# State at the half of the sequence from a weighted sum over time, with TensorE fed zeros until data arrive

## The edit

The state at the end of the first half is h = a^T h0 + sum over t of a^(T-1-t) B u_t. After the change TensorE forms V = sum over t of u_t times a^(T-1-t), a matrix of 1024 inputs by 1024 states with time as the contraction (16 steps of 128 tokens, 2 halves of 512 states, 8 blocks of 128 inputs: 256 matmuls of 128x128 by 128x512, the number that it had for B u). VectorE multiplies each bank of V by B elementwise and adds up, and 8 matmuls with a column of ones sum over the partitions. The table of powers is built on the chip: ScalarE takes ln|a| of a row that is broadcast to all partitions and then exp(k ln|a|) in 32 pieces; VectorE clamps each and gives it the sign. The 32 scans of the first half go away. The input of the first half comes by time instead of by feature, in pieces; B comes in two halves of 1 MB in bf16 after or between them. Three pieces of input come unconverted and are cast on VectorE, as one of B and one of u did before. TensorE starts with 22 matmuls of zeros. Blocks 0 and 1 of the own chunk 0 stand ahead of the sum over partitions. The loads from `u_own` chunk 0 on keep their order in the queue.

```diff
+PTOP = 1e34
+WARM = 22
+RAW = 3
+U_PIECES = [(0, 3, 4), (0, 4, 6), (0, 6, 8), (0, 8, 12), (0, 12, 16), (1, 0, 8), (1, 8, 16)]
...
-    u_pre = dt("u_pre", [NCH, 128, KC * CH], F32, "ExternalInput")
+    u_pre = dt("u_pre", [2, 128, NT * 512], F32, "ExternalInput")
+    arow = dt("arow", [1, D], F32, "ExternalInput")
+    kcol = dt("kcol", [128, NT + 1], F32, "ExternalInput")
...
-    bmt = dt("bmt", [KC, 128, D], F32, "ExternalInput")
+    bmt = dt("bmt", [2, 128, KC * 512], F32, "ExternalInput")
...
+    upre = [at(16 * h, NT * 512, BF16) for h in range(2)]
+    pw = [at(176 + 2 * j if j < NT - 1 else 32, D, BF16) for j in range(NT)]
+    es = [at(34 + 2 * h, 512, F32) for h in range(2)]
+    et = [at(38 + 2 * h, 512, F32) for h in range(2)]
+    lna = at(42, D, F32)
+    u_raw = [at(46 + 2 * i, 512, F32) for i in range(RAW)]
+    zeros = at(160, 640, BF16)
+    kcol_sb, lnc, ones = at(55, NT + 1, F32), at(55.25, KC, F32), at(55.5, 1, BF16)
+    eb = [at(53 + h, 512, BF16) for h in range(2)]
...
-    u_first = [at(8 * g, KC * CH, BF16) for g in range(NCH)]
-    u_slot = [at(136, KC * CH, BF16), at(144, KC * CH, BF16), at(128, KC * CH, BF16)]
-    uT = u_first + [u_slot[1], u_slot[0], u_slot[2], u_slot[1]]
+    uT = [at(kb, KC * CH, BF16) for kb in (144, 136, 128, 144)]
...
+    def adds_by(k):
+        return k - (1 if k >= 4 else 0)
...
-        sp.dma_start(b_raw, bmt[0]).then_inc(s_braw, 16)
+        sp.dma_start(kcol_sb, kcol).then_inc(s_kcol, 16)
+        sp.dma_start(lna[:, 0:512], arow[:, 0:512].to_broadcast([128, 512])).then_inc(s_arow[0], 16)
+        sp.dma_start(lna[:, 512:1024], arow[:, 512:1024].to_broadcast([128, 512])).then_inc(s_arow[1], 16)
+        sp.dma_start(u_raw[2], u_pre[0][:, 1024:1536]).then_inc(s_raw[2], 16)
...
-        sp.wait_ge(s_bu, blk(2, KC - 1))
+        sp.wait_ge(s_v, 10)
         sp.dma_start(gam, grow.to_broadcast([128, D])).then_inc(s_gb, 16)
         sp.dma_start(bet, brow.to_broadcast([128, D])).then_inc(s_gb, 16)
+        sp.wait_ge(s_bu, 1)
...
+    def load_bmt(g, h):
+        g.dma_start(bmt_s[:, h * KC * 512:(h + 1) * KC * 512], bmt[h]).then_inc(s_bmt[h], 16)
+
+    def load_upre(g, i):
+        h, lo, hi = U_PIECES[i]
+        g.dma_start(upre[h][:, lo * 512:hi * 512], u_pre[h][:, lo * 512:hi * 512]).then_inc(s_upre[i], 16)
...
-        for k in range(1, 4):
-            load_pair(g, 0, k, s_u0)
-        for n in range(1, 4):
-            load_bmt(g, n)
-        for k in range(4):
-            load_pair(g, 1, k, s_u1)
-        for n in range(4, KC):
-            load_bmt(g, n)
-        for i in range(2, NCH + 1):
-            load_uT(g, i)
+        for i in range(5):
+            load_upre(g, i)
+        load_bmt(g, 0)
+        load_upre(g, 5)
+        load_upre(g, 6)
+        load_bmt(g, 1)
+        load_uT(g, 0)
         g.dma_start(dmt_s, dmt).then_inc(s_dmt, 16)
         g.dma_start(cmt_s, cmt).then_inc(s_cmt, 16)
-        load_uT(g, NCH + 1)
+        load_uT(g, 1)
         g.dma_start(wq_s, wq).then_inc(s_wq, 16)
         g.dma_start(keys_s, keyspad).then_inc(s_keys, 16)
         g.dma_start(id_b[:], identm).then_inc(s_id, 16)
-        load_uT(g, NCH + 2)
-        g.wait_ge(s_u0[0], 1)
...
+    bmt_blk = lambda kc, n: bmt_s[:, kc // 4 * KC * 512 + n * 512 + kc % 4 * 128: kc // 4 * KC * 512 + n * 512 + (kc % 4 + 1) * 128]
+
+
+    def pe_warm(t):
+        t.wait_ge(s_zero, 1)
+        for k in range(WARM):
+            t.matmul(ps[7][:], zeros[:, 0:128], zeros[:, 128:640], start=True, stop=True)
+
+
+    def pe_v_part(t, g, b, j):
+        m = t.matmul(ps[b][:], upre[g][:, j * 512 + b % 4 * 128: j * 512 + (b % 4 + 1) * 128],
+                     pw[j][:, b // 4 * 512:(b // 4 + 1) * 512], start=(j == 0), stop=(j == NT - 1))
+        if j == NT - 1:
+            m.then_inc(s_v, 1)
+
+
+    def pe_v(t):
+        for j in range(NT - 4):
+            if j < RAW:
+                t.wait_ge(s_ucast, j + 1)
+            else:
+                for i in range(5):
+                    if U_PIECES[i][1] == j:
+                        t.wait_ge(s_upre[i], 16)
+            for nh in range(2):
+                t.wait_ge(s_pw, 2 * j + nh + 1)
+                for b in range(4 * nh, 4 * nh + 4):
+                    pe_v_part(t, 0, b, j)
+        t.wait_ge(s_upre[4], 16)
+        t.wait_ge(s_pw, 2 * NT)
+        for b in range(8):
+            for j in range(NT - 4, NT):
+                pe_v_part(t, 0, b, j)
+        for b in range(8):
+            t.wait_ge(s_em, b + 1)
+            for j in range(NT):
+                if b == 0 and j % 8 == 0:
+                    t.wait_ge(s_upre[5 + j // 8], 16)
+                pe_v_part(t, 1, b, j)
+
+
+    def pe_hpre(t):
+        for n in range(KC):
+            if n == 0:
+                t.wait_ge(s_es, adds_by(15))
+            m = t.matmul(ps[7][:, n:n + 1], eb[n // 4][:, n % 4 * 128:(n % 4 + 1) * 128], ones, start=True, stop=True)
+        m.then_inc(s_hpre, 1)
+
+    own_bank = lambda c, n: ps[n] if c == 0 else ps[n % 2]
+
+    def pe_own_bu(t, c, n):
+        if c > 0:
+            t.wait_ge(s_scan, blk(c, n) - 2)
+        elif n == 7:
+            t.wait_ge(s_init2, 1)
...
+        pe_warm(t)
+        pe_v(t)
+        for n in range(2):
+            pe_own_bu(t, 0, n)
+        pe_hpre(t)
+        for n in range(2, KC):
...
+    def act_lna(sc, h):
+        a = lna[:, h * 512:(h + 1) * 512]
+        sc.wait_ge(s_arow[h], 16)
+        sc.activation(a, a, AF.Exp).then_inc(s_lna, 1)
+        sc.wait_ge(s_lna, 4 * h + 1)
+        sc.activation(a, a, AF.Ln, bias=1.0).then_inc(s_lna, 1)
+        sc.wait_ge(s_lna, 4 * h + 2)
+        sc.activation(a, a, AF.Ln).then_inc(s_lna, 1)
+
+    def act_pw(sc, j, h):
+        if j == 0:
+            sc.wait_ge(s_kcol, 16)
+            sc.wait_ge(s_lna, 4 * h + 4)
+        sc.activation(pw[j][:, h * 512:(h + 1) * 512], lna[:, h * 512:(h + 1) * 512], AF.Exp,
+                      scale=kcol_sb[:, j:j + 1]).then_inc(s_pexp, 1)
...
-        sc.dma_start(u_raw, u_pre[0][:, 0:2 * CH]).then_inc(s_uraw, 16)
+        for i in range(2):
+            sc.dma_start(u_raw[i], u_pre[0][:, i * 512:(i + 1) * 512]).then_inc(s_raw[i], 16)
+        sc.wait_ge(s_ones, 1)
+        sc.activation(spa[:, 0:1], ones, AF.Exp).then_inc(s_softplus, 1)
+        for h in range(2):
+            act_lna(sc, h)
+            if h == 0:
+                act_pw(sc, 0, 0)
+        act_pw(sc, 0, 1)
+        for j in range(1, 4):
+            act_pw(sc, j, 0)
+            act_pw(sc, j, 1)
         sc.wait_ge(s_vec, 64)
+        sc.wait_ge(s_softplus, 1)
         sc.activation(spa[:], a_fm[:], AF.Exp).then_inc(s_softplus, 1)
         sc.wait_ge(s_softplus, 2)
-        sc.activation(spa[:], spa[:], AF.Ln).then_inc(s_softplus, 1)
+        sc.activation(spa[:], spa[:], AF.Ln, bias=1.0).then_inc(s_softplus, 1)
+        sc.wait_ge(s_softplus, 3)
+        sc.activation(lnc, spa[:], AF.Ln).then_inc(s_softplus, 1)
+        for j in range(4, 6):
+            act_pw(sc, j, 0)
+            act_pw(sc, j, 1)
+        sc.wait_ge(s_apow, 1)
+        sc.activation(lnc, lnc, AF.Exp).then_inc(s_apow, 1)
+        for j in range(6, NT):
+            act_pw(sc, j, 0)
+            act_pw(sc, j, 1)
...
+    def dve_lna(v, h):
+        a = lna[:, h * 512:(h + 1) * 512]
+        v.wait_ge(s_lna, 4 * h + 3)
+        v.tensor_scalar(a, a, -1e4, None, ALU.max).then_inc(s_lna, 1)
+
+    def dve_pw(v, j, h):
+        a = pw[j][:, h * 512:(h + 1) * 512]
+        if j == 0 and h == 0:
+            v.wait_ge(s_kcol, 16)
+        v.wait_ge(s_pexp, 2 * j + h + 1)
+        v.tensor_scalar(a, a, PTOP, kcol_sb[:, NT:NT + 1], ALU.min, ALU.mult).then_inc(s_pw, 1)
+
+    def dve_ucast(v, j):
+        v.wait_ge(s_raw[j], 16)
+        v.tensor_copy(upre[0][:, j * 512:(j + 1) * 512], u_raw[j]).then_inc(s_ucast, 1)
+
+
+    def dve_e(v, g, b):
+        k = 8 * g + b
+        h = b // 4
+        r = b % 4 + 4 * g
+        w = bmt_s[:, g * KC * 512:(g + 1) * KC * 512].rearrange("p (n c) -> p n c", n=KC)[:, 4 * h:4 * h + 4, b % 4 * 128:(b % 4 + 1) * 128]
+        v.wait_ge(s_v, k + 1)
+        if b == 0:
+            v.wait_ge(s_bmt[g], 16)
+        if r > 0 and k >= 3:
+            v.wait_ge(s_es, adds_by(k - 2))
+        dst = es[h] if r == 0 else et[k % 2]
+        v.tensor_tensor(dst.rearrange("p (n c) -> p n c", n=4), ps[b][:].rearrange("p (n c) -> p n c", n=4), w,
+                        ALU.mult).then_inc(s_em, 1)
+        if r > 0:
+            v.wait_ge(s_em, k + 1)
+            if r > 1:
+                v.wait_ge(s_es, adds_by(k - 1))
+            v.tensor_tensor(eb[h] if r == 7 else es[h], es[h], et[k % 2], ALU.add).then_inc(s_es, 1)
...
-        v.wait_ge(s_braw, 16)
-        v.tensor_copy(bmt_s[:, 0:D], b_raw).then_inc(s_bmt[0], 1)
-        v.wait_ge(s_uraw, 16)
-        v.tensor_copy(uT[0][:, 0:2 * CH], u_raw).then_inc(s_u0[0], 1)
-        v.wait_ge(s_softplus, 1)
-        v.tensor_scalar(spa[:], spa[:], 1.0, None, ALU.add).then_inc(s_softplus, 1)
```

(157 more changed lines are left out.)

## The computation

```python
a = -jax.nn.softplus(A_diag)                        # 1024 states, |a| near ln 2, always negative
bu = jnp.einsum('bld,nd->lbn', u, Bmat)             # 1024 x 1024
def step(x, bu_t):
    x = a * x + bu_t
    return (x, x)
_, xs = jax.lax.scan(step, x_init, bu)              # over 4096 tokens
y = jnp.einsum('lbn,on->blo', xs, Cmat) + jnp.einsum('bld,od->blo', u, Dmat)
# exact GELU, LayerNorm, clamp, x = LayerNorm(x + y), then
sim = ...            # q = x Wq, product keys, two top-8, softmax
w = silu((x @ de[idx]) * softmax(scores));  experts = sum w * ue[idx]
dense = silu(x @ Wup.T) @ Wdown.T
x = LayerNorm(x + dense + experts)
```

## The kernel as it stood

| | before |
|---|---|
| time, median of 3 runs | 1180.67 us (1180.11 to 1181.37) |
| the profiled execution, span of its slowest core | 1179.9 us |
| spans of the 8 cores in it | 1173.8 to 1179.9 us |
| TensorE busy | 1145.6 us (97%) |
| VectorE, ScalarE, GpSimd busy | 997.3, 585.0, 237.3 us |
| the chain that ended last | PE 92%, ACT 3%, issue 2%, DMA 1%, POOL 1%, DVE 1% |
| HBM read, written | 141.90 MB, 16.78 MB |

### One profiled run, no edit

One profiled execution on the slowest core, in us unless ns is written; L12 is line 12 of the kernel. 1 busy time (PEld: TensorE's weight loads), 2 busy tenths in 40 slices (PEclk: granted clock), 3 DMA queues, 4 the chain that ended last, 5 costly groups with the idle time before them and its releaser, 6 DMA issues.

```text
span 1179.9 us, 16278 instructions; the slowest of 8 cores (1173.8 to 1179.9 us)
## 1 busy us (share of the span) xinstructions
PE 1145.6 (97%) x5346; PEld 522.1 (44%) x5440; DVE 997.3 (85%) x1034; ACT 585.0 (50%) x630; POOL 237.3 (20%) x348
## 2 busy tenths in 40 slices
PE   4999999999999999999999999999999999999997
PEld 1444444444444444444444444444444444444443
DVE  2775589989999999999999797978879797979774
ACT  0002577798675464535344343525352435658572
POOL 5001333257100001130000111100000130737350
PEclk9999999999999999999999999999999999999999
DMA  9999232267942217887132558913136696233123
GB/s 145 170 180 169 76 106 73 90 156 197 183 109 45 81 36 135 159 131 148 36 89 63 101 101 121 202 32 81 36 83 97 125 151 127 54 90 99 45 90 116
DMA packets 117874, 127.60 MB, mean 108 GB/s; under 512 B 73120, under 2 KB 73248, under 8 KB 116640
## 3 DMA queue, kind: packets, MB, share of 16 engines
q0 software_dynamic: 23472, 54.18, 27.7%
q1 hardware_dynamic: 94032, 71.60, 24.1%
q10 hardware_dynamic: 288, 0.79, 0.2%
HBM read 141.90 MB, written 16.78 MB: 134 GB/s over the span
## 4 chain that ended last, share of the span: by engine, by line
PE 92%; ACT 3%; issue 2%; DMA 1%; POOL 1%; DVE 1%; ACTq 0%; DVEq 0%; POOLq 0%
PE ps L613 19%; PE ps L609 19%; PE ps L590 18%; PE ps L574 18%; PE ps L488 7%; PE ps L517 4%; PE ps L510 3%; PE ps L456 2%; PE ps L558 2%; DMA arena<-bmt 1%; PE ps L544 0%; ACT arena L829 0%; ACT arena L821 0%; ACT L790 0%; ACT L833 0%
## 5 line engine op out<-in xcount | busy, mean ns | idle before, releaser
L853 ACT ACTIVATE arena<-arena 128x4096 bf16<-128x4096 bf16 x64 | 231.4, 3615 | 219.5 <-DVE arena L1228 219.5
L609 PE MATMUL ps<-arena 128*128 128x512 bf16 x992 | 239.4, 379 | 2.8 <-ACT arena L861 1.2
L613 PE MATMUL ps<-arena 128*128 128x512 bf16 x1018 | 241.4, 379 | 0.3
L574 PE MATMUL ps<-arena 128*128 128x512 bf16 x993 | 223.6, 379 | 3.2 <-ACT arena L849 1.2
L590 PE MATMUL ps<-arena 128*128 128x512 bf16 x1024 | 226.2, 379 | 0.4 <-ACT arena L861 0.4
L574 PEld LDWEIGHTS ps<-arena 128*128 128x128 bf16 x1024 | 99.5, 98 | 125.4 <-issue 7.6
L609 PEld LDWEIGHTS ps<-arena 128*128 128x128 bf16 x1024 | 100.1, 98 | 122.0 <-issue 1.6
L590 PEld LDWEIGHTS ps<-arena 128*128 128x128 bf16 x1024 | 100.2, 98 | 121.2 <-issue 0.9
L613 PEld LDWEIGHTS ps<-arena 128*128 128x128 bf16 x1024 | 100.2, 98 | 120.8
L1213 DVE TENSOR_TENSOR arena<-arena 128x4096 bf16<-128x4096 bf16 x64 | 146.4, 2287 | 2.8 <-DVE arena L1204 0.5
L1228 DVE TENSOR_TENSOR arena<-arena 128x4096 bf16<-128x4096 bf16 x64 | 146.4, 2287 | 2.5
(11 more groups left out here) (100 smaller groups left out, 882.0 us busy)
## 6 DMA issues: line engine op xcount, KB each, us to landing
arena<-x1t_h SPq DMA_DIRECT2D x16, 1024.0 KB, 6.1
arena<-xy_h SPq DMA_DIRECT2D x64, 256.0 KB, 2.9
arena<-det POOLq DMA_DIRECT2D x32, 256.0 KB, 5.7
arena<-u_tok SPq DMA_DIRECT2D x16, 512.0 KB, 3.8
arena<-wupt POOLq DMA_DIRECT2D x32, 256.0 KB, 7.6
arena<-wdnt POOLq DMA_DIRECT2D x32, 256.0 KB, 9.0
arena<-uem POOLq DMA_DIRECT2D x32, 256.0 KB, 13.5
out<-arena POOLq DMA_DIRECT2D x10, 512.0 KB, 3.0
```

The costliest lines, as they stand in the source:

```text
L574: m = t.matmul(ps[h][:], x1T[n % 2][:, tt * D + kc * 128: tt * D + (kc + 1) * 128], half(wg, h)[:, kc * 512:(kc + 1) * 512], start=(kc == ...
L609: t.matmul(bank[:], hs_block(n, ic)[:, tt * 128:(tt + 1) * 128], half(wd, h)[:, ic * 512:(ic + 1) * 512], start=(ic == 0), stop=False)
L613: m = t.matmul(bank[:], sT[(4 * n + tt) % 6][:, ec * 128:(ec + 1) * 128], half(we, h)[:, ec * 512:(ec + 1) * 512], start=False, stop=(ec = ...
L853: sc.activation(mw[q % 2], mw[q % 2], AF.Silu, scale=1.0 / XS).then_inc(s_silu, 1)
```

## Expected

TensorE bounds the kernel, loads its first 20 us; the 9 to 11 us earlier start mostly becomes waiting for input, leaving 1.1 us plus 0 to 4 (2 likely) from the queue: about 3 us faster, 1177.6 us, range 1173 to 1181.2.

## On the chip

Slower: a run takes 0.87% more time than it did.

The kernel after takes 1191.37 us (median of 4 runs, 1190.69 to 1192.95), against 1181.02 us for the kernel before beside it: a ratio of 1.0087, 95% interval 1.0072 to 1.0102, so it is slower by about 10 us. The slowest core of the profiled execution is core 2 (span 1191.2 us; 1176.9 us for the same core before), so what follows reads core 2 on both sides.

A forecast was written before the change was run, and what follows sets the result against it.

The forecast's parts named there:

- TensorE's work on the first half stays, 256 matmuls, 55 us: TensorE, first half: the change does not shorten its work; 256 matmuls stay, at 8 in 1.73 us, 55 us.
- The start comes forward to about 9 us and wins 9 to 11 us: TensorE's start: one small input piece and one table piece ready near 9 us, about 9 to 11 us won.
- Zeros warm the clock: TensorE's start: zeros warm the clock before the first step; no separate size given.
- 8 small matmuls add about 1 us: TensorE, first half: 8 small matmuls add about 1 us, while removing the 32 scans gives nothing.
- The queue of loads takes back most of the gain, first at the second half of the input, then at chunk 1 of the own input: Loads before own chunk 1: unmoved queue turns most gain into waits; chunk 1 lands at 91.8 us, TensorE otherwise there near 83.
- The queue itself gains 0 to 4 us, 2 likely: Queue of loads: longer rows than the small pieces of before gain 0 to 4 us, 2 likely.
- The forecast counted 0.25 MB more: Queue of loads: the row of a and the third unconverted piece add about 0.25 MB.
- The strongest way to the other side: Whole kernel: queue gains nothing, extra bytes delay it, TensorE restarts at low clock after idling, 1182 us; chance of slower 0.09.
- 1.1 us on the core that the forecast read: Own chunk 1, kernel before: its load lands at 91.8 us, 1.1 us before TensorE used it.

## Looking back

### Why the prediction was wrong

The forecast was 3 us faster, with 1173 to 1181.2 us; the kernel became 10 us slower, 1191.37 us.

The main cause is one instruction's place in ScalarE's program. The table of powers is made by ScalarE in 32 pieces, and between the eighth and the ninth stands the softplus of a small vector, with a wait for four small loads. The last of them, half a KB, was issued at 8.29 us behind two broadcast rows and an input piece, and landed at 31.8 us on core 2; before the change it was issued at 3.40 us and landed at 15.6 us. In a run that issued the four vectors ahead of the rows (and made the table of a constant) it landed at 15.7 us (core 6). ScalarE works in order, so 24 pieces that needed nothing from that load stood behind it for 10.98 us, and TensorE stood 7.55 us and then did its next matmuls at half the clock, which costs about 2.8 us by an estimate from the times of its matmuls. With that work moved behind the table (below: the vectors' work late), and nothing else, the kernel took 1183.28 us, a ratio of 1.0014 to the kernel before (1.0004 to 1.0024) instead of 1.0087: more than four fifths of the loss.

Point by point:

- "TensorE's work on the first half stays, 256 matmuls, 55 us": right. With the vectors' work late, 252 of the matmuls take 55.86 us, the first of them at half the clock, and 54.55 us with 50 matmuls of zeros ahead.
- "The start comes forward to about 9 us and wins 9 to 11 us": this is the step that failed. It counted when the first piece of the table would be ready, took the other 31 for granted, and put ScalarE's wait for the small vectors at nothing. Even the first was late: the row of a landed near 10.5 us, three functions on ScalarE of 0.63 us each and VectorE's clamp followed, and the first four matmuls began at 14.58 us, the next at 17.89 us, where the kernel before was in steady work from 16.77 us on the same core (19.88 us on the core that the forecast read). The 9 to 11 us were not there in this kernel, and the wait described above came on top.
- "Zeros warm the clock": they do, but the 22 ended too early. They were done at 8.7 us, and after 5.90 us of idling TensorE was at 0.50, 1.2 GHz. Without them the kernel took 1193.77 us, a ratio of 1.0104 (1.0086 to 1.0122) whose interval overlaps that of the kernel after, so no effect of the 22 is shown. With the vectors' work late, and 50 of them instead of 22, the first four matmuls took 1.03 us instead of 1.87. The Trainium skill, "TensorE: Matmul & The Clock Gate", section "Part 1: The HAM clock gate", says that the array has a cold and a warm level, 1.2 and 2.4 GHz, and its section "Wait — 56ns, not 53.3ns?" that matmuls of 512 columns start 426.7 and 215.7 ns apart at these. The traces agree within 3%: 8 matmuls take 1.73 us in steady work, 0.216 us each, and 3.3 us, 0.415 us each, right after the idle time in the run with 50 zeros, where 0.50 was granted.
- "8 small matmuls add about 1 us": less than that, 0.34 us busy, and 0.42 us between the two groups that stand around them.
- "The queue of loads takes back most of the gain, first at the second half of the input, then at chunk 1 of the own input": the mechanism was right. The measured kernel didn't reach it, as it came too late to wait. With the vectors' work late and a table that waits for no load the sum over time started at 8.67 us on the slowest core, TensorE then waited 4.65 us for the last piece of the first-half input and 4.50 us for chunk 1, and the kernel took 1186.58 us.
- "The queue itself gains 0 to 4 us, 2 likely": at most 0.9 us, and a loss where it counted. On core 2 chunk 1 landed at 89.5 us before (11.83 + 77.7) and 88.6 us after (8.04 + 80.6), but at 93.3 us with the vectors' work late and at 94.2 us with 50 zeros as well, when TensorE came early enough to need it. The bytes explain most of it. The forecast counted 0.25 MB more; it is 0.26 MB on SyncE's and ScalarE's queues and 0.13 MB in GpSimd's, which now also brings the first piece of B. At the 166 GB/s that the DMA engines moved until chunk 1 was there (vectors' work late; 170 GB/s before) this is worth about 2.3 us, by this estimate. The first tile of the untransposed input, 512 KB or 3.2 us at the same rate, was issued at 59.69 us before, ahead of chunk 1, but in the kernel after only at 87.09 us, since TensorE's progress releases it: 89.5 + 2.3 - 3.2 = 88.6 us, as measured. In the early runs the tile was out at 73 to 76 us and shared the engines with C and chunk 1 again, which gives up to 91.8 us; the 1.5 to 2.4 us above that are open.
- The strongest way to the other side, "extra bytes, idling and a low clock, 1182 us", is near what the kernel does once ScalarE's wait is gone: 1183.28 us, and 1184.96 us with 50 zeros. Of the measured loss it has the low clock after idling, about 2.8 us; but what TensorE idled for was ScalarE's wait for a tiny load, and not the large loads in GpSimd's queue.

That the loads are the second limit is shown by taking 1 MB of them away, the loads of gamma and beta. With the vectors' work late and 50 zeros the ratio to the kernel before went from 1.0034 to 0.9979 (0.9968 to 0.9989), and chunk 1 landed at 88.1 instead of 94.2 us on core 2; the kernel before, with the same 1 MB less, stayed at 1.0003 (0.9991 to 1.0014). So the change can win 2.4 us (1179.52 against 1181.88 us beside it). The one run that did had the vectors' work moved, longer zeros and 1 MB less in the queue, and the last is right only for this input, where gamma is one and beta zero; whether the longer zeros are needed for it was not tried.

What stays open: why the cores differ (with 50 zeros, TensorE got chunk 1 between 91.61 us on core 5 and 94.38 us on core 1), and the last 1.5 to 2.4 us of the queue's lag in the early runs on core 2. Nor did any run issue the small vectors first with the true table, which would be the plain repair.

### What to carry to other kernels

When work moves to an engine, read that engine's whole program between the pieces, and each load it waits for, not only the first piece: an in-order engine makes every later piece as late as its latest bystander. A tiny load can be as late as what stands ahead of it in its queue: half a KB landed at 31.8 us behind two broadcast rows, and at 15.7 us ahead of them. So issue it first or use it last. And when the loads run at their limit, starting the compute early buys only as much as the next load in line has to spare, here 1.1 us on the core that the forecast read and 0.1 us on core 2; find that number first, and ask what the earlier progress releases onto the same DMA engines.

### What the hardware showed that was not expected

- Four vectors of 4 KB and less on SyncE's queue, behind two broadcast rows and one piece of 256 KB each: the first issue took 3.43 us instead of 0.42 us, the last was issued at 8.29 us instead of 3.40 us, and took 23.5 us to land instead of 12.2 us. In the run that put them ahead of the rows, with a table of a constant, `selv` was issued at 3.40 us and landed 12.3 us later. The Trainium skill, "DMA: Bandwidth & Descriptors", section "Queues, rings and completion order", says that SyncE's queue is one ring on each of the 16 DMA engines that all queues share, and that its descriptors are consumed in ring order. By that rule a vector stands behind the rows of the same queue; the landing times agree in their order: the input piece at 15.2 us (2.48 + 12.7), then the vectors at 17.2, 20.4, 26.0 and 31.8 us. What holds the last three back for so long after the piece is down is not shown.
- Starting earlier can cost more than it wins: an idle stretch of 4.72 us is followed by 8 matmuls that take 1.6 us longer, while one of 1.59 us is followed by none. This is the larger part of why the kernel with 50 zeros, 2.2 us earlier at y on core 2, was 2.5 us later at the second tile of y than the one with 22; the rest is chunk 1, which was there 0.9 us later. The length of the idle stretch alone does not tell: one of 3.55 us was followed by the slow 8 matmuls on core 1 of the run with a table of a constant (3.57 us) and not on core 7 of the run with 50 zeros (1.89 us).
